# Second attention: keys kept in two copies, each with one head's rows cleared, and score products over all 128 rows

**Profiler page.** The page is one execution under the profiler, slowest core; times in us unless marked ns, Lnnn a source line. Parts: engine busy times, 40 slices in busy tenths (PEclk is TensorE's granted clock), DMA queues, the critical chain, the costliest instruction groups (busy, mean ns, idle before and its releaser), DMA issues.

```text
span 602.2 us, 12491 instructions; the slowest of 8 cores (592.1 to 602.2 us)
## 1 busy us (share of the span) xinstructions
PE 542.1 (90%) x4485; PEld 437.0 (73%) x4485; DVE 366.0 (61%) x1099; ACT 278.0 (46%) x670; POOL 224.0 (37%) x391
## 2 busy tenths in 40 slices
PE   4799999999988899869988799999999995999898
PEld 2577878788764799747977467676786783789897
DVE  5588988888856865685454275636464746762311
ACT  2277978788674653423214122222232124454443
POOL 6667678776326206020463236330010264220000
PEclk9999999999999998969998799989798998899999
DMA  7554463352304231004305300000000000000000
GB/s 151 150 153 127 118 174 104 85 140 57 104 3 144 71 82 35 2 1 128 111 1 171 110 0 1 1 1 1 1 1 7 5 2 0 2 1 1 0 10 10
DMA packets 38679, 34.08 MB, mean 57 GB/s; under 512 B 7469, under 2 KB 33397, under 8 KB 38490
## 3 DMA queue, kind: packets, MB, share of 16 engines
q1 hardware_dynamic: 37610, 32.73, 20.0%
q10 hardware_dynamic: 1008, 0.56, 0.4%
HBM read 22.77 MB, written 0.26 MB: 38 GB/s over the span
## 4 chain that ended last, share of the span: by engine, by line
PE 56%; DVE 8%; ACT 3%; issue 2%; POOL 1%; DVEq 0%; ACTq 0%; POOLq 0%
PE ps L1332 52%; PE ps L1336 3%; DVE arena L2555 1%; ACT arena L921 1%; DVE xl L2602 1%; ACT arena L892 1%; DVE arena L2647 0%; POOL arena L3152 0%; DVE st L457 0%; DVE nmx L2235 0%; DVE smx L2230 0%; DVE cand L2562 0%; POOL rstd L474 0%; ACT oT L895 0%; ACT L1186 0%
## 5 line engine op out<-in xcount | busy, mean ns | idle before, releaser
L1332 PE MATMUL ps<-arena 77*32 77x128 f32 (+12 forms) x3520 | 404.2, 290 | 11.5 <-POOL arena L3152 2.6
L1332 PEld LDWEIGHTS ps<-arena 128*128 128x128 f32 (+7 forms) x3520 | 320.0, 151 | 67.4 <-issue 28.5
L892 ACT ACTIVATE arena<-ps 128x256 f32<-128x256 f32 (+4 forms) x185 | 64.8, 368 | 73.6 <-PE ps L1336 38.5
L977 ACT ACTIVATE arena<-ps 77x512 f32<-77x512 f32 x128 | 72.2, 588 | 3.9 <-PE ps L1332 2.7
L1336 PE MATMUL ps<-eye,arena 128*128 128x128 f32 (+2 forms) x294 | 54.1, 291 | 19.2 <-DVE arena L2402 6.6
L1336 PEld LDWEIGHTS ps<-eye,arena 128*128 128x128 f32 (+2 forms) x294 | 35.7, 147 | 38.9 <-issue 24.7
L2318 DVE TENSOR_REDUCE smx<-ps 128x4 f32<-128x308 f32 x64 | 50.2, 786 | 6.9 <-PE ps L1332 6.2
L2729 DVE TENSOR_TENSOR arena<-ps,arena 128x384 f32<-128x384 f32 x24 | 13.4, 559 | 41.4 <-PE ps L1332 41.4
L1313 ACT ACTIVATE arena<-ps,b 128x256 f32<-128x256 f32 x64 | 26.8, 470 | 25.5 <-PE ps L1332 25.0
L3125 POOL TENSOR_TENSOR arena<-band,kern 128x768 f32<-128x768 f32 x12 | 18.4, 1535 | 45.7 <-DMA b<-b_dram 23.3
L1214 ACT ACTIVATE arena<-ps 128x336 f32<-128x336 f32 (+1 forms) x40 | 12.3, 352 | 48.5 <-PE ps L1336 48.5
(11 more groups left out here) (308 smaller groups left out, 752.6 us busy)
## 6 DMA issues: line engine op xcount, KB each, us to landing
arena<-arena SPq DMA_DIRECT2D x36, 128.0 KB, 2.5
arena<-arena SPq DMA_DIRECT2D x54, 57.8 KB
arena<-w_dram SPq DMA_DIRECT2D x8, 256.0 KB, 3.3
arena<-w_dram SPq DMA_DIRECT2D x1, 2048.0 KB, 9.1
arena<-bfly_up_dram SPq DMA_DIRECT2D x7, 256.0 KB, 3.2
arena<-bfly_dn_dram SPq DMA_DIRECT2D x7, 256.0 KB, 2.7
xl<-x_dram SPq DMA_DIRECT2D x3, 512.0 KB, 4.4
arena<-arena SPq DMA_DIRECT2D x24, 64.0 KB, 2.6
```

Source lines behind the costliest of these rows:

```text
L892: e.activation(out_, in_, ACT.Copy).then_inc(s[name], 1)
L977: e.activation(PT0[0:NT, b % 2, 4 * k:4 * k + 4, :].rearrange("p h q -> p (h q)"), ps[0:NT, st_bank(b, k), :], ACT.Exp, scale=HD ** -0.5). ...
L1332: return e.matmul(o_, lhsT, rhs, start=start, stop=stop)
```

**Starting point.**

- time, median of 3 runs: 609.77 us (601.46 to 623.15)
- the profiled execution's own time: 603.99 us
- its span, slowest core (core 4): 602.2 us
- spans of the cores: 592.1 to 602.2 us
- TensorE matmul / weight load busy: 542.1 us (90%) / 437.0 us (73%)
- VectorE / ScalarE / GpSimd busy: 366.0 us (61%) / 278.0 us (46%) / 224.0 us (37%)
- TensorE's share of the chain that ended last: 56%
- mean granted TensorE clock of the cores: 0.952 to 0.965

**Reference program.**

```python
lat, ctx = layernorm(latents, ...), layernorm(context, ...)
q = (lat @ Wq).reshape(b, n, 16, 64).transpose(0, 2, 1, 3)      # 16 heads of width 64
k, v = split(ctx @ Wkv)                                          # the same shape, 77 tokens
attn = clip(einsum('bhnd,bhsd->bhns', q, k) * 64 ** -0.5, -11.0, 11.0)
out = einsum('bhns,bhsd->bhnd', softmax(attn, axis=-1), v)
return out.reshape(b, n, 1024) @ Wo + bo
```

**Change tried.** The eviction of a key chunk becomes two activations on ScalarE instead of one. Each multiplies by a column of ones and zeros, one per partition: the first copy (kT1) keeps rows 0 to 63, the second (kU1) rows 64 to 127, and the other rows are zero. The columns come as two more columns of a constant that was loaded already. The second copy lies in the input tile, in the part of the other cores' batches, so ScalarE first waits until the router has read those. A score product then takes all 128 rows of the copy of its head, and all 128 rows of the queries.

```diff
+KEY_BATCHES = -(-8 * OWN * NT // XL)
...
-        ln1 = sb("ln1", [P, 4])
+        ln1 = sb("ln1", [P, 6])
...
+        kU1 = xl[:, OWN:OWN + KEY_BATCHES, :].rearrange("p b d -> p (b d)")[:, 0:8 * OWN * NT].rearrange("p (c b t) -> p c b t", c=8, b=OWN)
...
             def keys1(c):
                 l1c.wait(e, "k_ps", 0, c + 1)
                 whole = ps[:, key_bank(c), 0:OWN * NT].rearrange("p (b t) -> p b t", b=OWN)
-                copy(kT1[:, c], whole, l1c, "k_act")
+                e.activation(kT1[:, c], whole, ACT.Identity, scale=ln1[:, 4:5])
+                e.activation(kU1[:, c], whole, ACT.Identity, scale=ln1[:, 5:6]).then_inc(l1c["k_act"], 1)
...
+            l0r.wait(e, "route", (OWN + KEY_BATCHES - 1) // 2, 1)
             for c in range(4):
                 keys1(c)
...
                     h = head1(c, j)
-                    r = HD1 * (h % 2)
-                    m = mm(ps[0:NT, 2 + c % 2, j * P:(j + 1) * P], kT1[r:r + HD1, h // 2, b, :], qT1[r:r + HD1, h // 2, b, :])
+                    m = mm(ps[0:NT, 2 + c % 2, j * P:(j + 1) * P], (kT1, kU1)[h % 2][:, h // 2, b, :], qT1[:, h // 2, b, :])
...
+        "ln1": np.concatenate([col("L1_xattn_ln_l_w", "L1_xattn_ln_l_b", "L1_xattn_ln_c_w", "L1_xattn_ln_c_b"),
+                               (width[:, None] // HD1 == np.arange(2)[None, :]).astype(np.float32)], axis=1),
```

More of the change, by code:

```diff
@@ L3250 @@
         "w1_0": a["L0_ffn_W1"], "w2_0": a["L0_ffn_W2"],
-        "ln1": col("L1_xattn_ln_l_w", "L1_xattn_ln_l_b", "L1_xattn_ln_c_w", "L1_xattn_ln_c_b"),
+        "ln1": np.concatenate([col("L1_xattn_ln_l_w", "L1_xattn_ln_l_b", "L1_xattn_ln_c_w", "L1_xattn_ln_c_b"),
+                               (width[:, None] // HD1 == np.arange(2)[None, :]).astype(np.float32)], axis=1),
         "wq1": a["L1_xattn_Wq"], "wkv1": a["L1_xattn_Wkv"], "wo1": a["L1_xattn_Wo"],
```

**Outcome.** Faster: a run takes 1.0% less time than it did.

The changed kernel takes 599.94 us (median of 20 runs) against 608.32 us for the kernel before over as many runs. The ratio is 0.990, with a 95% interval of 0.987 to 0.993: about 6 us faster. In some executions of any of these kernels the cores of one die run at a lower granted clock and the time is longer (up to 667.7 us); the ratios here leave those out and the medians do not, so that a ratio and its two medians can differ (599.94 to 608.32 alone would be 0.986). The three first runs of the kernel before (609.77 us) are among its 20.

What follows compares the result with a forecast made beforehand. TensorE was taken to bound the second attention; 1.3 us of copies less 2.5 us of breaks gave -1.2 us, 608.6 us from the 609.8 us median. With the runs' spread, 606.5 us was likeliest, range 599 to 614 us.

Steps and rivals of the forecast that it cites:

- What bounds the attention: Second attention: TensorE bounds it, 7.87 us in the last batch; score weight loads stay 0.107 us each with 128 rows.
- The price of a break: TensorE's weight loads in the second attention: idle 0.17 us ahead of a score group, 0.16 us behind, about 0.33 us together.
- How many breaks count: Second attention: ten score groups on the chain, about 3.3 us, counted as 2.5 us because of clamps and divisions.
- The cost of the copies: ScalarE around the router: eight more evictions of 0.50 us, 4.0 us in all, of which about 1.3 us reaches the end.
- The sum: Whole kernel: 1.3 us of copies less 2.5 us of breaks, -1.2 us, so 608.6 us against the 609.8 us median.
- a danger: Whole kernel: a few us more run at lower clock, part of the 617 us case; slower by over 2% 0.04.

**Why the prediction was right in direction and too small in size.**

The main cause of the 1.0% is that TensorE no longer changes between products over 64 and over 128 rows. Each change there and back left 0.335 us in which TensorE loaded no weights. With products over 128 rows and everything else as before, keys copied once, the second attention took 48.2 us on the median core against 51.75 us, and the kernel 602.4 us against 609.6 us (ratio 0.991); with the keys copied twice and products over 64 rows it took 605.8 us (ratio 0.999).

- **What bounds the attention.** The forecast was that TensorE's records lie on the chain, that a score product's weight load takes the same time over 128 rows, and that in each later batch two of the four groups of scores count, as the other two fall under VectorE's division. It held: 8 score records load in 0.87 us against 0.86 us, and the last batch's 64 records fell from 7.87 to 7.19 us, two breaks.
- **The price of a break,** which is one such change there and back. It was put at 0.33 us for a group, by adding the two idle stretches of the weight loads. It held. Four score and four value products in turn took 2.94 us over 64 rows and 1.60 us over 128, which is 0.335 us for each there and back. The Trainium skill, page "TensorEngine Tiling (Array Packing)", section "Key Properties", says that a change of tiling mode, unlike a change of tile, drains TensorE; the trace agrees, and prices it for this kernel.
- **How many breaks count.** This step was mis-sized. The forecast named ten groups, four in the first batch and two in each later one, and then counted only 2.5 of their 3.3 us, as faster products would meet the clamps and divisions sooner. The groups were too few: the first run of 96 records, up to the first turns of outputs, holds six of them and not four, as the next batch's first two groups have query products of 256 columns between them. It fell from 14.32 us (core 4 before) to 12.30 us (core 7 after): 2.0 us, six times 0.33. With two groups in each later batch that is twelve, 4.0 us. The deduction was near in size and had another cause: on core 2, at full clock in both traces, the attention shrank by 3.36 us, and the middle one of the three later batches lost 0.50 us because VectorE's clamp of its last scores took 1.61 us instead of 1.10 us, beside GpSimd's work. The median core gained 3.5 us where 2.5 were forecast.
- **The cost of the copies.** The forecast was 1.3 us: four late copies more, 2.0 us, on top of an exponential 0.4 us late, less 1.12 us of ScalarE's idle time ahead of the first value copy. The runs give 0.55 to 0.6 us, by the stretch with the bisection: 76.6 us before, 77.15 after, 77.2 with the keys copied twice and products over 64 rows, 76.65 with one copy and products over 128 rows. The 2.0 us were right: eight late copies begin 0.40 us apart where four began 0.31 us apart, and from the exponential to the first value copy it takes 1.97 us more (core 4 before, core 7 after). But the row was misread: the 1.12 us of idle time stand ahead of the second value copy. That one comes 0.69 us later, and the third comes 5.55 us after the exponential on five of the eight cores, as on four of them before. What failed is the step that whatever delays the value copies reaches the end; most of it fades within three of them. Which wait carries the remaining 0.55 us is open.
- **The sum.** It was -1.2 us, and the kernel gained about 6 us (ratio 0.987 to 0.993). The stretches of the median core give +0.55 and -3.5, about -3 us. Taken as means of the eight cores, the two profiled executions differ by 4.9 us: the attention by -3.6, the piece ahead of it, which holds the first break, by -0.5, the router's stretch by +0.6, and all that lies behind the attention by -1.3 us. The edit changes nothing there, and with one copy of the keys and products over 128 rows that part was 0.2 us longer than before; so the -1.3 us is not shown to belong to the change. Part of it may be the clock, for which the forecast had no term except as a danger. Over 10 executions of the kernel before, taken beside the runs above, and 18 of the changed one, the mean of the eight cores' spans fell from 598.5 to 593.6 us and their mean granted clock rose from 0.9566 to 0.9588; the cores of the kernel before are 4.9 us longer for each 0.01 of clock, so that rise is worth 1.1 us, an estimate. The last 1 to 2 us lie between the mean core and the slowest: their median time stood 8.7 us above the mean span before and 6.0 us after. Why is open.
- **Why the range held.** That was luck in good part. The likeliest time of 606.5 us was 6.6 us too high, and the range of 599 to 614 us held the 599.9 us by 0.9 us. It reached that low because the first three runs of the kernel before were spread by 22 us, not because the sum allowed for a gain of 6 us. The 606.5 us already lay 2.1 us below what the sum gave from the first median of 609.8 us (608.6 us); over 20 runs that median is 608.3 us.

That fewer breaks also bring a steadier clock is not shown. There is a sign of it in the other direction: with score and value products in turn, 64 rows took 620.8 to 637.7 us in four executions, where twelve more breaks account for 4 us; in the longest, on three cores that had come to the attention as usual, the clock was at 0.50 for over 20 us in it. The same turns over 128 rows took 597.2 to 600.3 us, also in four. But such drops of the clock come with the usual number of breaks too, and four executions are few. How much of the change's 6 us comes that way stays open.

**What to carry to other kernels.**

Look in the weight-load timeline for small idle stretches that end in "issue" at the edges between products of different row counts, and multiply one such pair by how often the order of work switches on the chain. Either make the operands the same height, with zeros for the rows that don't belong (here 0.335 us for each switch against 0.6 us of copies in all), or put the products of one height together: two groups on different row halves, joined in three of the four batches, need no second copy; the kernel gained as much (ratio 0.990), though the attention shrank by 2.15 us and not by 3.5. Count the groups in the first and last batches too, where the order differs.

**What was not expected of the hardware.**

- Products over rows 0 to 63 followed at once by products over rows 64 to 127 overlap in part: 16 weight loads took 1.37 us where 8 took 0.86 us. The same section of the Trainium skill's page "TensorEngine Tiling (Array Packing)" says that different tiles can load and multiply in parallel; the trace agrees for one group after another, with a second group at 0.51 us. Over 128 rows, 16 loads (a group of scores and the 8 value records behind it) took 1.84 us.
- VectorE's clamp of 77x512 values takes 0.36 to 0.42 us with GpSimd idle, and between 0.41 and 2.03 us where GpSimd multiplies 128x768 values at the same time (core 7, before and after). One such clamp, 1.61 us long instead of 1.10, gave back 0.50 us of the gain on core 2.
- The kernel before, with the last group's score products and the value products behind them taken in turn, has 16 breaks of 0.335 us in place of 4 there. It ran in its profiled execution for more than 20 us at half the granted clock on several cores, though TensorE's busy time showed 9.39 to 10.00 us of every 10. That the breaks brought it about is not shown: a like drop appears now and then with their usual number. With the keys copied twice and products over 64 rows, core 4 shows this (the granted clock is the first number after POOL's).

```profile
292.00:302.00 10.00, 9.00 (x74) 8.15 (x72) 6.97 (x7) 2.59 (x5) 9.53 (x7) 1.00 0.01 2
302.00:312.00 10.00, 10.00 (x51) 8.56 (x51) 4.32 (x6) 2.54 (x5) 5.58 (x4) 0.55 0.01 2
```

The attention took 58.3 us on that core and 58.4 us on core 5, against 51.1 to 52.8 us on the other six.
